# One product for both heads' sums, one projection for two batches, and stacked queries made in three parts

**Profile.** One profiled execution on the slowest core, in us unless ns is written; L12 is line 12 of the kernel. 1 busy time (PEld: TensorE's weight loads), 2 busy tenths in 40 slices (PEclk: granted clock), 3 DMA queues, 4 the chain that ended last, 5 costly groups with the idle time before them and its releaser, 6 DMA issues.

```text
span 1128.9 us, 33888 instructions
## 1 busy us (share of the span) xinstructions
PE 1073.1 (95%) x13294; PEld 876.2 (78%) x13294; DVE 782.6 (69%) x2178; ACT 775.0 (69%) x1389; POOL 650.3 (58%) x635
## 2 busy tenths in 40 slices
PE   4689999999999999999999999999899999899997
PEld 3478988989899898989989989795677788455553
DVE  6557777777777777777777777636566665688777
ACT  5457767777777776767777776545355555889996
POOL 3578888888888888888888887634611110000000
PEclk9989999999999999999999999989999999999999
DMA  8664454444545346345445534149269993122121
GB/s 228 213 188 120 137 149 117 131 146 127 124 139 148 112 132 166 100 133 162 111 123 154 134 109 134 39 148 187 59 151 216 218 206 63 51 59 57 41 67 24
DMA packets 167725, 144.62 MB, mean 128 GB/s; under 512 B 37472, under 2 KB 143376, under 8 KB 167568
## 3 DMA queue, kind: packets, MB, share of 16 engines
q1 hardware_dynamic: 166560, 137.09, 46.9%
q10 hardware_dynamic: 1008, 5.38, 1.4%
HBM read 76.28 MB, written 8.09 MB: 75 GB/s over the span
## 4 chain that ended last, share of the span: by engine, by line
PE 90%; SPq 3%; DVE 2%; ACT 2%; issue 1%; DMA 1%; POOL 1%; ACTq 0%; DVEq 0%
PE ps_t L1788 26%; PE ps_o L1803 15%; PE ps_s L1778 14%; PE ps_s L1079 4%; PE ps_o L1046 4%; PE ps_m L1746 4%; PE ps_t L753 3%; PE ps_s L992 3%; PE ps_t L1020 2%; PE ps_m L1094 2%; PE ps_t L1094 2%; PE ps_o L1094 2%; PE ps_m L1821 2%; SPq L385 2%; PE ps_t L1079 1%; PE ps_o L1812 1%
## 5 line engine op out<-in xcount | busy, mean ns | idle before, releaser
L1645 DVE CUSTOM_DVE_ANT_0 sc<-ps_s,bias_sb 128x500 f32<-128x500 f32 x672 | 441.9, 674 | 192.8 <-PE ps_s L1778 188.7
L1521 ACT ACTIVATE ptT<-ps_t 125x512 f32<-125x512 f32 x672 | 381.1, 611 | 199.1 <-PE ps_t L1788 191.0
L1788 PEld LDWEIGHTS ps_t<-id_sb,sc 128*125 128x125 f32 x2688 | 403.5, 190 | 23.4 <-issue 0.6
L1387 POOL TENSOR_SCALAR sc<-sc,negmax 128x1500 f32<-128x1500 f32 x224 | 339.4, 1515 | 119.8 <-DVE negmax L1653 116.6
L1788 PE MATMUL ps_t<-id_sb,sc 128*125 128x128 f32 x2688 | 407.1, 274 | 0.0
L1778 PE MATMUL ps_s<-kst,qbd 120*128 120x500 f16 x672 | 258.0, 385 | 14.3 <-POOL qbd L1370 8.9
L1803 PE MATMUL ps_o<-ptT,vp 125*17 125x112 f32 x6144 | 172.6, 261 | 0.4 <-issue 0.4
L1803 PEld LDWEIGHTS ps_o<-ptT,vp 125*17 125x17 f32 x6144 | 140.5, 98 | 15.9 <-issue 0.8
L1370 POOL TENSOR_TENSOR qbd<-qs,window_sb 120x280 f16<-120x280 f16 x160 | 100.5, 652 | 6.9 <-DMA qs<-q_hl 6.9
L1189 DVE TENSOR_TENSOR kst<-kst 128x448 f16<-128x448 f32 x128 | 78.0, 622 | 33.9 <-ACT kst L1166 33.5
L1778 PEld LDWEIGHTS ps_s<-kst,qbd 120*128 120x128 f16 x672 | 67.4, 100 | 41.8 <-POOL qbd L1370 16.1
(11 more groups left out here) (232 smaller groups left out, 1426.6 us busy)
## 6 DMA issues: line engine op xcount, KB each, us to landing
kst<-kT SPq DMA_DIRECT2D x240, 118.1 KB
kst<-hl SPq DMA_DIRECT2D x240, 118.1 KB
kv<-in_ctx_dram SPq DMA_DIRECT2D x24, 672.0 KB
kvx<-in_ctx_dram SPq DMA_DIRECT2D x12, 672.0 KB
kst<-in_ctx_dram SPq DMA_DIRECT2D x12, 672.0 KB
sc<-w_rows SPq DMA_DIRECT2D x32, 224.0 KB, 3.4
k_kept<-kT SPq DMA_DIRECT2D x8, 756.0 KB, 5.5
ptT<-k_kept SPq DMA_DIRECT2D x8, 756.0 KB, 8.2
```

Of the source, the lines that this page charges most:

```text
L1387: pool.tensor_scalar(sc[:, s, :], sc[:, s, :], negmax[:, s:s + 1], 1.0, ALU.add, ALU.mult).then_inc(shifted, 1)
L1521: act.activation(turned(t, q), ps_t[0:KP, q, :].rearrange("p (c r) -> p c r", r=P), ACT.Exp).then_inc(probs, 1)
L1645: dve.tensor_tensor_reduce(out=sc[:, s, KT * j:KT * (j + 1)], in0=ps_s[:, j, 0:KT], in1=bias_sb[:, t, KT * j:KT * (j + 1)], scale=SCALE0, ...
L1788: last = pe.transpose(ps_t[0:KP, q, P * c:P * (c + 1)], sc[:, slot(n), KP * cc:KP * (cc + 1)], id_sb[:, :])
```

**Timings so far.**

| what | value |
|---|---|
| median of 3 executions | 1131.0 us (1127.9 to 1131.23) |
| profiled execution, its own time | 1130.75 us |
| span in the profile | 1128.9 us |
| PE (TensorE) busy | 1073.1 us, 95% |
| DVE (VectorE) busy | 782.6 us, 69% |
| ACT (ScalarE) busy | 775.0 us, 69% |
| POOL (GpSimd) busy | 650.3 us, 58% |
| share of PE in the chain that ended last | 90% |
| granted TensorE clock, mean | 0.989 |

**Reference program.**

```python
q = _split_heads(queries, H)      # (32, 16, 56, 8)
k = _split_heads(keys, H)         # (32, 16, 1500, 8)
v = _split_heads(values, H)
logits = jnp.einsum('bhqd,bhkd->bhqk', q, k) + bias
weights = jax.nn.softmax(logits * (1.0 / np.sqrt(hd)), axis=-1)
attn = jnp.einsum('bhqk,bhkd->bhqd', weights, v)
combined = attn.transpose(0, 2, 1, 3).reshape(B, Sq, H * hd)
return combined @ w_out
...
x = x + jnp.tanh(g_xattn[0]) * _L0_xattn_ref(_layernorm(x, axis=-1), ctx_1024, ctx_1024, fside_1x16xSxS2_0, L0_xattn_w_out)
```

**Modification.**

- Two columns of ones stand behind each pair of values (18 columns in place of 17); one row of the result holds the sums for each head's mask, and `half_sb` keeps row 16 with the first head and row 17 with the second.
- `spread_sums` multiplies the added halves by one matrix, in place of two masked halves by two matrices. It waits for `add_heads`, and stands in tile 6 behind the first third of the transposes, in place of the end of tile 5.
- `own_heads` goes from tile 5 to tile 4, `add_heads` from tile 6 to tile 4, `values` from tile 4 to tile 5.
- `project` and `update` work on two batches at once, every second batch; `r_inv` has room for two.
- The stacked queries of the next batch are made in tiles 0, 2 and 3 (one, one and three groups), in place of tiles 3 and 5 (three and two).

```diff
@@ -42,9 +42,10 @@
 PAIR = 2 * HD
 NP = H // 2
 PC = 2 * S
-VS = PAIR + 1
+VS = PAIR + 2
 SLOTS = 4
 KEYS_AT = (1, 4, 5)
+QUERIES_AT = {0: (0,), 2: (1,), 3: (2, 3, 4)}
 HIGH_AT = {6: (3, 0), 0: (2, 1), 1: (2, 2)}
 HIGH_FIRST = {2: (2, 0), 3: (2, 1), 4: (2, 2), 6: (3, 0)}
 LOW_AT = {0: (2, 0), 1: (2, 1), 2: (2, 2)}
@@ -113,9 +114,9 @@
         rowsum = sb("rowsum", [P, 2, 1])
         o_mask = sb("o_mask", [P, 2, 2, S])
         o_sum = sb("o_sum", [P, 2, S])
-        r_inv = sb("r_inv", [P, 2, S])
+        r_inv = sb("r_inv", [P, 2, 2, S])
         wout_sb = sb("wout_sb", [P, 2, D])
-        spread_sb = sb("spread_sb", [P, 2, P])
+        spread_sb = sb("spread_sb", [P, P])
         window_sb = sb("window_sb", [P, WIN], F16)
         half_sb = sb("half_sb", [P, 2])
         id_sb = sb("id_sb", [P, P])
@@ -403,7 +404,7 @@
             return b + d, (w + d) % RING, k + (w + d) // RING
 
 
-        NORM_IN = {1: (updated, (B - 3,) * (NQ - 1) + (B,)), 2: (mixed0, range(1, NQ + 1)), 3: (updated2, range(TC, TR + 1, TC))}
+        NORM_IN = {1: (updated, (B // 2 - 2,) * (NQ - 1) + (B // 2,)), 2: (mixed0, range(1, NQ + 1)), 3: (updated2, range(TC, TR + 1, TC))}
 
         def chunk(c):
             return slice(TQ * c, TQ * (c + 1))
@@ -1396,7 +1397,7 @@
             pool.memset(vp[:, :], 1.0).then_inc(v_ones, 1)
             for j in range(TH):
                 low(0, j)
-            pool.wait_ge(made, 7)
+            pool.wait_ge(made, 6)
             queries(0, (0, 1))
             for j in range(TH):
                 low(1, j)
@@ -1410,18 +1411,16 @@
                         low(b + lows[t][0], lows[t][1])
                     if b == 0 and t < TH:
                         queries(0, (t + 2,))
-                    if 0 < b < B - 1 and t == 3:
-                        queries(b + 1, (0, 1, 2))
-                    if t == 4:
+                    if 0 < b < B - 1 and t in QUERIES_AT:
+                        queries(b + 1, QUERIES_AT[t])
+                    if b > 0 and t == 4:
+                        add_heads(b - 1)
+                    if t == (4 if b == 0 else 5):
                         values(b)
-                    if 0 < b < B - 1 and t == 5:
-                        queries(b + 1, (3, 4))
                     if b == 0 and t == 5:
                         queries(1, (0, 1))
                     if b == 0 and t == 6:
                         queries(1, (2, 3, 4))
-                    if b > 0 and t == 6:
-                        add_heads(b - 1)
                     if b == B - 1 and t == 1:
                         for g in range(NG):
                             pool.wait_ge(kst_in[0][g], STACKED * (B // 2))
@@ -1524,7 +1523,7 @@
                 highs = HIGH_FIRST if b == 0 else HIGH_AT
                 for t in range(TILES):
                     n = TILES * b + t
-                    if b > 0 and t == 5:
+                    if b > 0 and t == 4:
                         own_heads(b - 1)
                     if b == B - 2 and t in (4, 5, 6):
                         square(act, 1, t - 4)
@@ -1560,15 +1559,16 @@
             dve.memset(eps_sb[:, :], EPS).then_inc(eps_set, 1)
             dve.memset(k16[96:P, :, :], 0.0).then_inc(k_zero, 1)
             dve.memset(wout_sb[:, :, :], 0.0).then_inc(made, 1)
-            dve.memset(spread_sb[:, 1, :], 0.0).then_inc(made, 1)
 
             dve.wait_ge(ident_in, 16)
-            own = id_sb[:, :].rearrange("p (j i) -> p j i", j=4)[:, :, PAIR:PAIR + 1]
-            spread0_v, spread1_v = (spread_sb[:, i, :].rearrange("p (j i) -> p j i", j=4) for i in range(2))
-            dve.tensor_copy(spread0_v, own.broadcast_to([P, 4, 32])).then_inc(made, 1)
-            dve.wait_ge(made, 3)
-            dve.memset(spread0_v[:, :, HD:2 * HD], 0.0).then_inc(made, 1)
-            dve.tensor_copy(spread1_v[:, :, HD:2 * HD], own.broadcast_to([P, 4, HD])).then_inc(made, 1)
+            id_v = id_sb[:, :].rearrange("p (j i) -> p j i", j=4)
+            sum_rows = [id_v[:, :, PAIR + h:PAIR + h + 1] for h in range(2)]
+            spread_v = spread_sb[:, :].rearrange("p (j i) -> p j i", j=4)
+            dve.tensor_copy(spread_v, sum_rows[0].broadcast_to([P, 4, 32])).then_inc(made, 1)
+            dve.wait_ge(made, 2)
+            dve.tensor_copy(spread_v[:, :, HD:2 * HD], sum_rows[1].broadcast_to([P, 4, HD])).then_inc(made, 1)
+            dve.tensor_reduce(half_sb[:, :], id_sb[:, :].rearrange("p (j i) -> p i j", j=4)[:, PAIR:PAIR + 2, :],
+                              axis=AX.X, op=ALU.add).then_inc(made, 1)
 
             def per_token(v):
                 return v.unsqueeze(2).broadcast_to([P, v.shape[1], D])
@@ -1613,7 +1613,8 @@
             turn_x(1)
             dve.wait_ge(early_in, 16 * len(early))
             dve.tensor_copy(lead, rows_head[:, :, 0:WR].unsqueeze(2).broadcast_to([P, 2, TERMS, WR])).then_inc(led, 1)
-            dve.tensor_tensor(half_sb[:, :], diag4_sb[:, 0:2], diag4_sb[:, 2:3].broadcast_to([P, 2]), ALU.add).then_inc(made, 1)
+            dve.wait_ge(made, 4)
+            dve.tensor_tensor(half_sb[:, :], diag4_sb[:, 0:2], half_sb[:, :], ALU.add).then_inc(made, 1)
             low_queries(0)
             spread_x(1)
             invert_x(1)
@@ -1656,20 +1657,20 @@
             def invert(b):
 
                 dve.wait_ge(spread_rows, b + 1)
-                dve.reciprocal(r_inv[:, :, :], r_acc).then_inc(inverted, 1)
+                dve.reciprocal(r_inv[:, :, b % 2, :], r_acc).then_inc(inverted, 1)
 
             def normalize(b):
 
                 dve.wait_ge(inverted, b + 1)
                 dve.wait_ge(summed, b + 1)
-                dve.tensor_tensor(r_inv[:, :, :], o_sum[:, :, :], r_inv[:, :, :], ALU.mult).then_inc(combined, 1)
+                dve.tensor_tensor(r_inv[:, :, b % 2, :], o_sum[:, :, :], r_inv[:, :, b % 2, :], ALU.mult).then_inc(combined, 1)
 
             def update(b):
-                dve.wait_ge(projected, b + 1)
-                if b == 0:
+                dve.wait_ge(projected, (b + 1) // 2)
+                if b == 1:
                     dve.wait_ge(gates_done, 1)
-                r = resid[:, S * b:S * (b + 1)]
-                dve.scalar_tensor_tensor(out=r, in0=ps_m[:, 0:S], scalar=gates[:, 0:1], in1=r,
+                r = resid[:, S * (b - 1):S * (b + 1)]
+                dve.scalar_tensor_tensor(out=r, in0=ps_m[:, 0:2 * S], scalar=gates[:, 0:1], in1=r,
                                          op0=ALU.mult, op1=ALU.add).then_inc(updated, 1)
 
             def batch(b):
@@ -1683,7 +1684,7 @@
                             invert(b - 2)
                         if b > 1 and t == 0 and j == 1:
                             normalize(b - 2)
-                        if b > 1 and t == 2 and j == 0:
+                        if b > 1 and b % 2 == 1 and t == 2 and j == 0:
                             update(b - 2)
                         if b == B - 2 and t in (4, 5, 6) and j == 1:
                             copy_centred(dve, 1, t - 4)
@@ -1693,7 +1694,6 @@
             invert(B - 2)
             normalize(B - 2)
             invert_std(dve, 1, 0, NQ - 1)
-            update(B - 2)
             invert(B - 1)
             normalize(B - 1)
             update(B - 1)
@@ -1718,7 +1718,7 @@
             def turn_q(c):
                 pe.wait_ge(x_norm, c + 1)
                 if c == 2:
-                    pe.wait_ge(made, 7)
+                    pe.wait_ge(made, 6)
                 if c == 3:
                     pe.wait_ge(xT_done, NQ)
                 for j, i in enumerate(GROUPS[c]):
@@ -1738,8 +1738,8 @@
                 pe.wait_ge(k_low, TH * b + j + 1)
                 if b > 0 or j > 0:
                     pe.wait_ge(kt_done, TH * b + j)
-                if j == 0 and b > 3:
-                    pe.wait_ge(updated, b - 3)
+                if j == 0 and b > 4:
+                    pe.wait_ge(updated, (b - 3) // 2)
                 for half in range(2):
                     for c in range(CT):
                         cc = CT * j + c
@@ -1807,18 +1807,16 @@
 
             def spread_sums(b):
 
-                pe.wait_ge(masked, 2 * (b + 1))
-                for h in range(2):
-                    last = pe.matmul(r_acc, spread_sb[:, h, :], o_mask[:, h, :, :], start=h == 0, stop=h == 1)
-                last.then_inc(spread_rows, 1)
+                pe.wait_ge(summed, b + 1)
+                pe.matmul(r_acc, spread_sb[:, :], o_sum[:, :, :], start=True, stop=True).then_inc(spread_rows, 1)
 
             def project(b):
                 pe.wait_ge(combined, b + 1)
-                if b == 0:
+                if b == 1:
                     pe.wait_ge(wout_in, 16 * len(w_outs))
                 pe.wait_ge(kt_done, TH * min(b + 4, B))
                 for i in range(2):
-                    last = pe.matmul(ps_m[:, 0:S], wout_sb[:, i, :], r_inv[:, i, :], start=i == 0, stop=i == 1)
+                    last = pe.matmul(ps_m[:, 0:2 * S], wout_sb[:, i, :], r_inv[:, i, :, :], start=i == 0, stop=i == 1)
                 last.then_inc(projected, 1)
 
```

(7 more changed lines are left out.)

**Effect.** Change in run time: -1.7%.

The changed kernel takes 1112.71 us (median of 4 executions, 1109.62 to 1114.09), the kernel before 1131.12 us (median of 4, 1127.9 to 1131.36). The ratio is 0.9833, with a 95% interval of 0.9813 to 0.9852: about 18 us less. The profiled execution is the shortest of the four, 1109.62 us with a span of 1107.8 us.

A forecast was written before the change was run, and what follows sets the result against it. The prediction took TensorE to bound the kernel where the change acts. From 1131 us it took 21 for the products and 3 for the early queries, and added 3 for the 18th column: 1110 us, range 1103 to 1120.

The forecast's parts named there:

- The early queries: At the batch's turn, next scores' weights wait 0.22 us for stacked queries; making these tiles earlier saves 0.1 us a batch, 3 us.
- every product which goes away shortens the time: Premise for TensorE in the changed stage, busy 596.1 of 600 us; holds if the new order makes no other engine late.
- The savings on the products: On TensorE, one spread product for two, one projection for two batches: each saves 0.33 us a batch, 10.5 us; together 21 us.
- the width of a projection: On TensorE, moving up to 112 columns costs nothing extra: one projection for two batches costs 0.65 us where two cost 1.30.
- The 18th column of the values: In the product with the values: up to 10 us lost if held by weights, nothing if by moved columns; 3 us taken.
- A reciprocal that ends too late: Ahead of the next values product: about 1 us late every batch, TensorE waits, 31 us lost, 1141 us; slower's chance 0.06.
- queries whose load has not landed by tile 0: GpSimd's queries, load needed three tiles earlier: alternative cause of the same 1 us a batch, 31 us lost; slower's chance 0.06.
- The estimate of 0.3 us of room: After the spread's move ahead of it, the 0.85 us reciprocal ends about 0.3 us before the next values product needs it.

**Why the prediction was right, and where its steps missed.**

The prediction was 1110 us (1103 to 1120), and 1112.7 us was measured. The direction and what bounds the stage were right: TensorE was busy for 596.1 of 600 us before and 584.6 of 588 us after. The sum came out near, but its terms did not; three steps missed, and the errors offset one another: too much was won by the products, too little by the queries, and a loss was counted that did not come. That the forecast was only 2.7 us off is therefore in part luck.

**The main cause.** TensorE bounds the stage, and its order became 0.70 us shorter in each batch (21.74 to 21.04 us). Most of that comes from one place. In the kernel before, two products of the sums and a wait for the stacked queries, which GpSimd makes, stood ahead of the first scores of the next batch, 0.75 us together; in the changed kernel these scores wait for nothing, and the one product that is left costs 0.20 us a little later. For this the products had to leave that place and the queries had to be early; neither is enough alone. With the queries put back late and all the rest of the change kept, the kernel took 1131.45 us, against 1131.1 us before: the whole gain was gone, and TensorE waited 0.70 us a batch, 19.7 us in 26 waits, for the queries. With the early queries alone on the kernel before it took 1126.8 us, 4.4 us less. With both it took 1112.7 us. So everything but the queries is worth 14 us where they are early and, taken together, nothing where they are late. This nothing is a sum, read from the rows and not from a run of each part: one projection for two batches saves about 0.22 us a batch in either case, and with late queries the product of the sums that is left, which now stands behind the wait in place of inside it, takes about the same amount back, 0.20 us.

**The early queries, taken as 0.1 us a batch out of a wait of 0.22 us, 3 us in all,** missed the mechanism. The step looked at the wait as it stood. Before, the two products of the sums ended at 411.48 us and the queries at 411.47 us: the wait was small because TensorE had these products to do meanwhile. With both products gone from there and the queries still late, the wait was 0.70 us. So the prediction's premise, that every product which goes away shortens the time, doesn't hold at that place: a product taken from there turns into a longer wait, unless the queries also come earlier. Alone this part brought 4.4 us by the medians and 6.1 us in the stage, inside the change 18.7 us.

**The savings on the products, half of 0.65 us a batch for the sums (10.5 us) and the same again for the projection,** were both too large, from one misreading: the busy time of a group was taken for the time that it keeps others back. It runs to the end of the last record, and that overlaps the records behind it. The groups of the transposes, the scores, the values, the keys and the sums add up to 346.7 + 215.1 + 147.0 + 45.6 + 18.1 = 772.5 us in these 600 us. What counts is the distance from the group's first weight load to the first one behind it: 0.43 us for two products of the sums and 0.20 us for one, 0.38 us for a projection of 56 columns and 0.42 us for one of 112. By these, one product of the sums less saves 0.23 x 32 = 7.4 us, and one projection for two batches (2 x 0.38 - 0.42) x 16 = 5.4 us. With the product made twice the stage was 7.4 us longer (4.1 us by the medians) and a batch 0.22 us; with the projection made for each batch 5.5 us (5.4 us) and a batch 0.22 us. For the projection the distance to the next load falls a little short, 0.17 us a batch: the loads right behind it also stand wider apart, and read to where the rows are alike again it is 0.22 us as well. The forecast had 21 us for both, measured are 13 in the stage. The Trainium skill ("Trainium Kernel Development and Optimization", Performance Expectations) calls matmul busy time a bad metric for how close a kernel is to roofline, because matmuls are pipelined. The traces here agree that they overlap, as the 772.5 us in 600 show.

**That the width of a projection costs nothing up to 112 columns** was nearly right: 0.42 us to the next load, in place of 0.38 with 56 columns.

**The 18th column of the values, taken as a loss of 3 us, a third of the 10 us it could cost,** was too much: 28.03 ns a record before and after, and 1.28 us from the start of a piece of 48 records to what follows it, with 17 columns and with 18. The Trainium skill ("TensorE: Matmul & The Clock Gate", LDWEIGHTS (loading the stationary operand)) has the load of weights go with their columns, which would be an estimate of one part in 17 more. The trace doesn't agree for so few columns: the mean record of the load stays at 97 to 98 ns with 17 and with 18, and no time is lost.

**A reciprocal that ends too late, or queries whose load has not landed by tile 0,** was the feared way to a slower kernel, with 31 us lost. Neither came. The estimate of 0.3 us of room was right: the reciprocal ends at 403.88 us and the product that waits for it loads weights at 404.21. GpSimd waited for the load of queries 6.8 us in the whole run, 6.9 us before.

Set together, the parts are 6.1 us (early queries on the kernel before), 7.4 us (sums) and 5.5 us (projection), 19 of the 22.5 us by which the stage is shorter; by the length of a batch they are 0.21, 0.22 and 0.22 us of the 0.70. Up to 0.6 us of the rest is where the record stands in its batch; some 3 us, about half of it inside the batches (0.05 us each), to which the new places of the masks, the sum of the halves and the copy of the values may contribute, were not taken apart.

**What to carry to other kernels.**

Price an instruction in a pipelined engine by what it moves: the start of the next one's weight load less its own, in the timeline, and never by the busy time of its group. If the loads behind it stand otherwise than they do without it, read on to where they are alike again. If the same work repeats, the length of one turn is the check: here it repeated to 0.01 us, where whole executions differed by some us. Before taking work from the bounding engine, look at what it meets next: a wait of 0.2 us behind the work means that something else ends at about the same time, and that what is removed comes back as waiting until that is made earlier as well. And do not move work from inside such a wait to behind it: where it stood it was free, behind the wait it costs its full price. An engine that is idle for part of the time can still be late through its order; ask which wait stands ahead of the work on it.

**What the runs showed that was not expected.**

- A product of f32 operands with 128 columns of weights, recorded as two instructions, holds TensorE for 0.20 us when one stands alone and 0.23 us more for a second one right behind it, though the first is recorded with 0.37 us.
- 17 or 18 columns of weights in the product with the values, four column groups side by side: 28.03 ns a record in both.
- A batch took the same time to 0.01 us, 24 times in a row (21.74 us before), while executions of the whole kernel before ranged over 9 us.
- A gap of 0.18 us stood behind the pieces of the product with the values that were looked at in every kernel, whatever came next and with no wait that the profile names in most of them.
